# Output offsets by broadcast DMAs, a sum moved to VectorE, and zero products in the layers of an eight-core kernel

## The chip, the cores and the metric

The kernel runs on the eight cores of one Trainium2 chip, two dies of four cores (cores 0 to 3 and 4 to 7). Each core computes one sequence of the batch by itself; all weights are repeated on every core, and no core talks to another. The metric is the device time of the slowest core in microseconds, the median of several executions. Engines are named PE (TensorE, matrix products; PEld is its weight load), DVE (VectorE), ACT (ScalarE), POOL (GpSimd) and SP (SyncE, which here only issues DMAs). Each engine runs its own list of instructions in order; semaphores order the engines against each other.

## The reference, cut to what matters

`x` has 512 tokens of 128 channels per core. Four blocks follow one another, each inside `x = x + layernorm(block(layernorm(x)))`:

```python
# block 1: six layers (DEPTH = 6, 8 heads of 16)
for i in range(DEPTH):
    xn = layernorm(x, ln1_w[i], ln1_b[i])
    q, k, v = xn @ wq[i], xn @ wk[i], xn @ wv[i]            # by heads
    attn = softmax(q, over channels) @ (softmax(k, over tokens).T @ v)
    x = attn @ wo[i] + bo[i] + x                            # bo: the output offsets
    xn = layernorm(x, ln2_w[i], ln2_b[i])
    x = leaky(xn @ w1[i]) @ w2[i] + x
# block 2: squared-relu FFN, then a count of spikes over five steps
# block 3: long convolution along the tokens by FFT, y = irfft(rfft(u) * rfft(k))
# block 4: gated channel mix with the shifted stream
```

The layer norms remove means, so the kernel keeps the stream centred, and the offset `bo[i]` enters with its own mean removed. Block 3 is done with real and imaginary parts as matrices: the product of two spectra is `re = re*kre - im*kim` and `im = re*kim + im*kre`.

## The kernel before, in words

A core keeps the stream as channels by tokens in `XS` (128 x 512) and cuts the 512 tokens into two halves of 256. A half of a layer is an item `i`; item `i` belongs to layer `i // 2` and half `i % 2`. Nearly every 128 x 256 product on PE in float32 is one source call and shows in the trace as two matmul rows. The weights of all layers are loaded in the first 30 us by a list of DMAs on the SP queue, one per layer, and the tail's weights behind them.

One layer goes like this. ACT squares the stream (`square1`), PE forms the variance with a matrix of 1/128 (`variance1`, L328), ACT makes the reciprocal root (`root1`), DVE scales (`normal1`), POOL applies the norm's weights (`affine`, L633, tile XA). PE forms keys (`keys`, L332, with the folded weights KF that POOL makes in `fold_attention`), `queries` and `values`; the softmaxes run on ACT, DVE and POOL; `weights_turn` and `queries_turn` are transposes; `context` (L359) multiplies values and keys. DVE masks the context, PE multiplies it with the output weights (`merge`, L368), DVE makes of it MM with the gain and the output bias BM (`merged`, L1026), and `attend` (L377) applies MM to the queries. DVE adds the residual, then come `variance2`, four `hidden` products, `scaled` on DVE, `leaky` on ACT and four `second` products, for each half.

The output offsets: the row `bo` (3 KB, all six layers) is loaded into one partition by an ACT-queue DMA. PE turns it into columns with twelve small matmul rows (`offsets_turn`, L316), ACT scales them by 1/8 into BOT (`offsets_copy`), and per layer PE multiplies a broadcast column with the centring matrix (`output_bias`, L322), whose result ACT copies to BM (`output_bias_copy`).

Other work around the change. `hidden_bias_product(l, f)` (L305) is a product with one column; four make the bias of the hidden layer and use the same PSUM bank as `output_bias`, so they wait for each other's copies. `centre(l)` on POOL (L609) takes the row means out of the output and second weights; it waits for two row sums by DVE (`row_sums`, L968). `exponents`, `coefficients` (POOL), `decay`, `powers` (DVE, ACT) and `kernel_slices` (PE) prepare the convolution kernel of block 3 between the layers' work. `warm(n)` (L281) issues n products of a zero tile, 128 x 512 in bfloat16, into a scratch bank; nobody reads them.

The tail's spectral part: `transform(g)` on PE for two groups g, then `products(g)` and `spectra(g)` on DVE (L1148). For group 0 the imaginary sum is made on POOL (`imaginary`, L665), for group 1 on DVE. `inverse` (L485) waits for them, `back_even` and `back_odd` on DVE combine, and `project_out` (L495) follows. `stream_turn` (L502) are four transposes of the stream that stand on PE between the transforms and the inverse products.

The order of work on every engine is a list written out by hand at the end of each engine's block; where the lists put a call is all that sets its place.

Of the kernel before, what the change touches and what calls it, by code (L numbers as in the profile page):

```python
# [102 lines left out]
def build(nc, x, layers, bo, dp, bins_, early, ssm, tail, out):  # L103
    ctx = ExitStack()
    with ctx:
# [6 lines left out]
        BO = sb("BO", LAYERS * P, rows=1)  # L112
# [27 lines left out]
        WSUM, BOT = sb("WSUM", 1 + FB), sb("BOT", LAYERS)  # L140
# [78 lines left out]
        def kernel_target(a, m):  # L219
# [3 lines left out]
            "bo_in early_in ssm_in late_in zero_set ones_set x_var x_ln x_rs x_cen xln_T xs_ready xc_T xc_ready "  # L223
            "k_f w1_f cb_ps bias_out wo_sum wo_c bo_T bo_c bm_ps bm_out "
# [5 lines left out]
            "t_sq t_var t_lv t_rs x1 fh_ps f_relu fh fy_ps ym spk cnt_ps x2 u_ps u_sum bands f_ps pr spectra imaginary inv_ps "  # L230
# [3 lines left out]
        s["x_in"] = [ctx.enter_context(nc.semaphore(f"x_in{h}")) for h in range(HALVES)]  # L234
        s["attn_in"] = ctx.enter_context(nc.semaphore("attn_in"))
# [14 lines left out]
        def _(sp):  # L250
# [16 lines left out]
        def _(pe):  # L267
# [30 lines left out]
            def input_centred_turn(h):  # L298
                pe.wait_ge(s["x_cen"], h + 1)
                if h == 0:  # L300
                    pe.wait_ge(s["bm_out"], 2)
                transposes(half(pPREP, h), half(XCT, h)).then_inc(s["xc_T"], 1)


            def hidden_bias_product(l, f):  # L305
                if f == 0:
                    weights_in(l)
                    if l == 0:
                        pe.wait_ge(s["bo_c"], 1)
                    if l:  # L310
                        pe.wait_ge(s["bm_out"], l)
# [3 lines left out]

            def offsets_turn():  # L316
                pe.wait_ge(s["bo_in"], 16)
                for l in range(LAYERS):
                    last = mm(pPREP[:, l:l + 1], BO[0:1, l * P:(l + 1) * P], ONE[0:1, :])
                last.then_inc(s["bo_T"], 1)  # L320

            def output_bias(l):  # L322
                pe.wait_ge(s["bias_out"], l + 1)
                pe.wait_ge(s["bo_c"], 1)
                mm(pPREP[:, P:2 * P], BOT[:, l:l + 1].broadcast_to([P, P]), CENT).then_inc(s["bm_ps"], 1)

# [88 lines left out]
            def spectrum(unit):  # L415
                part, k = divmod(unit, TILES)
                if unit == 0:
                    pe.wait_ge(s["late_in"], 32)
                    pe.wait_ge(s["kv"], 3)
                    pe.wait_ge(s["bm_out"], LAYERS)  # L420
# [112 lines left out]

            start(); warm(1); warm(1); warm(1); input_turn(0); warm(1); warm(1); input_turn(1); warm(1); warm(1)
            warm(1); variance1(0); keys(0); variance1(1); keys(1); offsets_turn(); warm(1); queries(0); values(0)
            queries(1); values(1); weights_turn(0); weights_turn(1); hidden_bias_product(0, 0)
            hidden_bias_product(0, 1); hidden_bias_product(0, 2); hidden_bias_product(0, 3); context(0); context(1)
            output_bias(0); queries_turn(0); warm(1); merge(0); hidden_bias_product(1, 0); hidden_bias_product(1, 1)
            queries_turn(1); attend(0); hidden_bias_product(1, 2); hidden_bias_product(1, 3); attend(1); hidden(0, 0)
            hidden(0, 1); hidden(1, 0); variance2(0); variance2(1); hidden(1, 2); hidden(0, 2); hidden(0, 3)  # L540
            hidden(1, 1); hidden(1, 3); second(0, 0); second(0, 1); second(0, 2); second(0, 3); second(1, 0)
            second(1, 1); second(1, 2); second(1, 3); output_bias(1); variance1(2); keys(2); variance1(3); keys(3)
            input_centred_turn(0); input_centred_turn(1); warm(1); warm(1); warm(1); warm(1); queries(2); values(2)
            weights_turn(2); queries(3); values(3); weights_turn(3); hidden_bias_product(2, 0); context(2)
            hidden_bias_product(2, 1); context(3); hidden_bias_product(2, 2); hidden_bias_product(2, 3)
            queries_turn(2); merge(1); queries_turn(3); output_bias(2); attend(2); attend(3); warm(1); hidden(2, 0)
            hidden(2, 2); variance2(2); variance2(3); hidden(2, 1); hidden(2, 3); hidden(3, 0); hidden(3, 2)
            hidden(3, 1); hidden(3, 3); second(2, 0); second(2, 1); second(2, 2); second(2, 3); second(3, 0)
            second(3, 1); second(3, 2); second(3, 3); variance1(4); keys(4); keys(5); variance1(5)
            hidden_bias_product(3, 0); hidden_bias_product(3, 1); hidden_bias_product(3, 2); hidden_bias_product(3, 3)  # L550
# [385 lines left out]
        def _(dve):  # L936
# [211 lines left out]
            def spectra(g):  # L1148
# [3 lines left out]
                if g:  # L1152
                    last = tt(im, im, blocks(PR, g), ALU.add)
# [194 lines left out]
```

## Time and profile before

| | |
|---|---|
| time, median of 2 runs | 185.44 us (185.42 to 185.47) |
| time of the profiled execution | 185.15 us |
| its span, slowest core (core 5) | 183.0 us |
| spans, cores 0 to 7 | 183.0, 182.4, 163.9, 164.1, 182.8, 183.0, 163.6, 164.2 us |
| mean granted PE clock, cores 0 to 7 | 0.840, 0.839, 1.000, 1.000, 0.842, 0.842, 1.000, 1.000 |
| busy on core 5 | PE 176.4, PEld 143.0, ACT 107.8, DVE 102.7, POOL 42.5 us |
| DMA | 9.12 MB, nearly all in the first 31 us |

The span runs from the first to the last instruction of a core; the time also holds what lies around it, 2.15 us here. The granted clock is the share of TensorE's full clock that the chip's throttle let through. A row of the order of time gives the start in us from the start of the span, the busy time, engine, source line, operation, output and inputs, shapes and count; rows of the same kind in succession are merged. Matmuls are pipelined and their ends are modelled, so the start of the next row tells more than the busy time. Line 269 is the helper of all matmuls, line 273 that of all transposes, so tiles tell what a row is: ONE,BO is `offsets_turn`, CONST,BOT `output_bias`, SQ,MEAN a variance, XS,KF keys, LAYER,XA queries and values, ET,VS context, LAYER,CT merge, QS,MM attend, XS,W1F hidden, HL,LAYER second, ZERO a zero product, LAYER with one column a hidden-bias product.

### The profile page before, as it was taken

How to read it: one execution, taken by the hardware profiler on the slowest of the kernel's cores; microseconds unless marked ns; L12 is line 12 of the kernel's file. 1: busy time of each engine (PE TensorE's matmuls, PEld its weight loads, DVE VectorE, ACT ScalarE, POOL GpSimd, SP SyncE). 2: the span in 40 equal slices, each digit the busy share in tenths (PEclk: the TensorE clock that was granted, in tenths of full speed). 3: DMA queues.
4: the chain of work that ended last, by engine and by line, in shares of the span. 5: the costliest groups of instructions: out<-in, count | busy, mean ns of one | idle time of the engine just before them, and what ended most of it. 6: DMA issues, size and time to landing. Idle time of an engine off the chain costs nothing.

```text
span 183.0 us, 2930 instructions; the slowest of 8 cores (163.6 to 183.0 us)
## 1 busy us (share of the span) xinstructions
PE 176.4 (96%) x959; PEld 143.0 (78%) x959; DVE 102.7 (56%) x336; ACT 107.8 (59%) x306; POOL 42.5 (23%) x77
## 2 busy tenths in 40 slices
PE   7999999999999999999999999999999998989993
PEld 2489887978888787978888787968888798865681
DVE  0667385736165563744456463857646646958244
ACT  2575799589454595657475585648558372023472
POOL 1027951649144331210022301220000000500000
PEclk9999998888888888888888888888888888888888
DMA  4999994000000000000000000000000000000001
GB/s 126 265 325 320 359 351 155 0 4 0 0 2 0 4 0 0 2 0 5 0 0 0 4 0 0 0 0 4 2 0 2 0 4 0 0 0 0 4 0 57
DMA packets 2691, 9.12 MB, mean 50 GB/s; under 512 B 242, under 2 KB 1651, under 8 KB 2548
## 3 DMA queue, kind: packets, MB, share of 16 engines
q1 hardware_dynamic: 2530, 8.67, 14.7%
q10 hardware_dynamic: 146, 0.27, 0.4%
q8 instruction: 8, 0.13, 0.3%
q14 instruction: 7, 0.06, 0.1%
HBM read 8.67 MB, written 0.26 MB: 49 GB/s over the span
## 4 chain that ended last, share of the span: by engine, by line
PE 91%; DVE 5%; ACT 1%; issue 1%; POOL 0%; DVEq 0%
PE PS L269 87%; PE PS L273 4%; DVE IST L1218 0%; POOL QN L646 0%; DVE E L1128 0%; ACT LV L691 0%; DVE GMV L1221 0%; DVE ET L1111 0%; DVE KN L1108 0%; DVE QMX L1005 0%; ACT RS L691 0%; DVE FLY L1066 0%; DVE W1F L1167 0%; DVE QD L1010 0%; ACT XP L694 0%
## 5 line engine op out<-in xcount | busy, mean ns | idle before, releaser
L269 PE MATMUL PS<-XS,W1F 128*128 128x256 f32 x96 | 27.3, 431 | 0.3
L269 PE MATMUL PS<-HL,LAYER 128*128 128x256 f32 x96 | 25.8, 427 | 0.0
L269 PEld LDWEIGHTS PS<-XS,W1F 128*128 128x128 f32 x96 | 20.2, 216 | 5.8 <-issue 2.5
L269 PEld LDWEIGHTS PS<-HL,LAYER 128*128 128x128 f32 x96 | 20.8, 217 | 3.6
L269 PE MATMUL PS<-SQ,MEAN 128*128 128x256 f32 x60 | 20.1, 438 | 0.0
L269 PE MATMUL PS<-ZERO 128*128 128x512 bf16 x57 | 18.5, 472 | 1.2 <-DVE ZERO L946 1.2
L691 ACT ACTIVATE SQ<-XS 128x256 f32<-128x256 f32 x26 | 10.7, 414 | 13.5 <-DVE XS L1047 9.4
L691 ACT ACTIVATE LV<-PS,EPSC 128x256 f32<-128x256 f32 x28 | 13.2, 470 | 7.4 <-PE PS L269 7.0
L640 POOL TENSOR_SCALAR XA<-XN,LAYER 128x256 f32<-128x256 f32 x12 | 6.6, 554 | 40.2 <-DVE XN L994 40.2
L269 PE MATMUL PS<-LAYER,XA 128*128 128x128 f32 x96 | 14.9, 306 | 0.0
L269 PEld LDWEIGHTS PS<-SQ,MEAN 128*128 128x128 f32 x60 | 12.2, 216 | 3.4 <-ACT SQ L691 1.5
L269 PEld LDWEIGHTS PS<-LAYER,XA 128*128 128x128 f32 x96 | 13.8, 218 | 0.5 <-issue 0.3
L269 PEld LDWEIGHTS PS<-ZERO 128*128 128x128 bf16 x57 | 6.6, 119 | 8.9 <-issue 7.3
L691 ACT ACTIVATE RS<-LV 128x256 f32<-128x256 f32 x30 | 12.5, 417 | 1.0
L1047 DVE TENSOR_TENSOR XS<-PS,XS 128x256 f32<-128x256 f32 x12 | 5.1, 425 | 12.4 <-PE PS L269 12.4
L1042 DVE TENSOR_TENSOR QD<-PS,RS 128x256 f32<-128x256 f32 x12 | 5.1, 423 | 12.2 <-PE PS L269 7.6
L646 POOL TENSOR_TENSOR QN<-QE,QRC 128x256 f32<-128x256 f32 x12 | 7.4, 620 | 10.3 <-DVE QRC L1016 9.9
L994 DVE TENSOR_TENSOR XN<-XS,RS 128x256 f32<-128x256 f32 x12 | 5.2, 433 | 8.0 <-ACT RS L691 7.9
L668 POOL TENSOR_TENSOR E<-E 128x256 f32<-128x256 f32 x1 | 1.0, 966 | 37.0 <-DVE E L1146 37.0
L269 PE MATMUL PS<-ET,VS 128*128 128x128 f32 x48 | 8.5, 318 | 0.0
L694 ACT ACTIVATE QS<-PS 128x256 f32<-128x256 f32 x12 | 4.6, 384 | 6.2 <-PE PS L273 6.0
L691 ACT ACTIVATE EK<-KN,NM 128x256 f32<-128x256 f32 x12 | 6.0, 500 | 3.7 <-DVE NM L989 3.7
(198 smaller groups left out, 361.4 us busy)
## 6 DMA issues: line engine op xcount, KB each, us to landing
LAYER<-in_layers SPq DMA_DIRECT2D x5, 770.0 KB, 12.4
LATE<-in_tail SPq DMA_DIRECT2D x1, 3137.5 KB, 22.8
LAYER<-in_layers SPq DMA_DIRECT2D x1, 576.0 KB, 6.5
XIN<-in_x SPq DMA_DIRECT2D x2, 128.0 KB, 4.5
CONST<-in_early ACTq DMA_DIRECT2D x1, 256.0 KB, 4.5
out<-QE SPq DMA_DIRECT2D x2, 128.0 KB, 1.9
LAYER<-in_layers SPq DMA_DIRECT2D x1, 194.0 KB, 4.8
STATE<-in_ssm SPq DMA_DIRECT2D x1, 128.0 KB
```

Source lines behind the costliest of these rows:

```text
L269: return nc.tensor.matmul(o, l, r, start=start, stop=stop, skip_group_check=True)
L273: last = nc.tensor.transpose(tile(o, j), tile(i, j), ID)
L640: ts(half(XA, h), half(XN, h), LAYER[l][:, LN:LN + 1], LAYER[l][:, LN + 1:LN + 2], ALU.mult, ALU.add).then_inc(s["xa"], 1)
L646: tt(heads(half(QN, h)), heads(half(QE, h)), QRC[:, a].unsqueeze(2).broadcast_to([P, TILES * HEADS // 2, DH]), ALU.mult).then_inc(s["q_nrm ...
L668: tt(im, im, blocks(PR, g), ALU.add).then_inc(s["imaginary"], 1)
L691: return nc.scalar.activation(o, i, f, **k)
L694: return nc.scalar.activation(o, i, ACT.Copy)
L994: tt(half(XN, h), half(XS, h), half(RS[0], h), ALU.mult).then_inc(s["xn"], 1)
L1042: tt(half(HB[f], h), hidden_part(h, f), half(RS[1], h), ALU.mult).then_inc(s["hb"], 1)
L1047: tt(half(XS, h), left(A[h]), half(XS, h), ALU.add).then_inc(s["resid2"], 1)
```

## The change

**Offsets.** BO becomes 128 partitions wide. SP loads layer 0's offsets by a DMA that repeats the 512-byte row on all partitions (64 KB), behind the convolution's inputs and ahead of layer 1's weights, and the other five layers' (320 KB) right behind layer 1's weights. The DMA on the ACT queue goes. DVE sums each layer's offsets along the row (`offset_sums`, two calls, for layer 0 and for the five others), POOL divides by 128 (`offset_means`) and makes BM with one small operation per layer (`output_bias`, now on POOL). `offsets_turn`, `output_bias` on PE and both ACT copies go; the waits on `bm_out` and `bo_c` on PE become waits on `bias_out`.

**Imaginary sum.** `imaginary` on POOL goes; `spectra(g)` on DVE makes both sums for both groups.

**Zero products.** `idle_query(i)` waits for the copied key weights of item i, `idle_key(i)` for the residual of item i - 2; each then writes a product of zeros, 128 x 256 in bfloat16, into the half bank that the following real product will overwrite. There are 24 of the first (four in each layer) and 10 of the second (two in each layer from layer 1 on). The number of `warm` products is the same (57 with 512 columns); some stand elsewhere.

**Orders.** All five lists are written anew. What moves, beside the above: in layer 0 the hidden-bias products stand ahead of the queries; later, one or two hidden-bias products of a layer stand between `merge` and `attend` or between the two `attend`. In layer 1 two of the four zero products of 512 columns ahead of the queries go; layer 2 has five there instead of three. DVE's `decay` moves from ahead of layer 0's query maxima to between the row sums of layer 1. POOL makes `exponents(0)` to `exponents(2)` and `fold_first(2)` between `centre(1)` and `fold_attention(1)`. In the tail, `stream_turn` moves behind the inverse products, `last_copy` on ACT moves up, and two zero products move from ahead of `gated_centre` to behind it.

```diff
-        BO = sb("BO", LAYERS * P, rows=1)
+        BO = sb("BO", LAYERS * P)
...
+            sp.dma_start(BO[:, 0:P], bo[:, 0:P].broadcast_to([P, P])).then_inc(s["bo_in"][0], 16)
             for l in range(1, LAYERS):
                 sp.dma_start(LAYER[l][:, :], layers[l]).then_inc(s["w_in"][l], 16)
+                if l == 1:
+                    sp.dma_start(BO[:, P:], bo[:, P:].broadcast_to([P, (LAYERS - 1) * P])).then_inc(s["bo_in"][1], 16)
...
+            def idle_query(i):
+                pe.wait_ge(s["et"], i + 1)
+                mm(left(B[i % 2]), ZERO[:, 0:P], ZERO[:, 0:HALF])
+
+            def idle_key(i):
+                pe.wait_ge(s["resid2"], i - 1)
+                mm(left(A[i % 2]), ZERO[:, 0:P], ZERO[:, 0:HALF])
...
-            def offsets_turn():
-                pe.wait_ge(s["bo_in"], 16)
-                for l in range(LAYERS):
-                    last = mm(pPREP[:, l:l + 1], BO[0:1, l * P:(l + 1) * P], ONE[0:1, :])
-                last.then_inc(s["bo_T"], 1)
-
-            def output_bias(l):
-                pe.wait_ge(s["bias_out"], l + 1)
-                pe.wait_ge(s["bo_c"], 1)
-                mm(pPREP[:, P:2 * P], BOT[:, l:l + 1].broadcast_to([P, P]), CENT).then_inc(s["bm_ps"], 1)
...
-                if blk % 2 == 0:
-                    pe.wait_ge(s["imaginary"], 1)
...
# PE, front
-            warm(1); variance1(0); keys(0); variance1(1); keys(1); offsets_turn(); warm(1); queries(0); values(0)
+            start(); warm(1); warm(1); warm(1); input_turn(0); warm(1); input_turn(1); warm(1); keys(0); variance1(0)
+            warm(1); variance1(1); keys(1); hidden_bias_product(0, 0); hidden_bias_product(0, 1)
+            hidden_bias_product(0, 2); hidden_bias_product(0, 3); warm(1); warm(1); queries(0); values(0)
...
# PE, layer 4, from its residual to its attend
-            second(7, 1); second(7, 2); second(7, 3); hidden_bias_product(5, 0); variance1(8); keys(8); variance1(9)
-            keys(9); kernel_slices(4); kernel_slices(5); queries(8); values(8); weights_turn(8); queries(9)
-            weights_turn(9); values(9); hidden_bias_product(5, 1); context(8); hidden_bias_product(5, 2); context(9)
-            hidden_bias_product(5, 3); queries_turn(8); merge(4); output_bias(5); queries_turn(9); attend(8)
-            attend(9); hidden(8, 0); hidden(8, 2); variance2(8); variance2(9); hidden(8, 1); hidden(8, 3)
+            second(7, 0); second(7, 1); second(7, 2); second(7, 3); idle_key(8); variance1(8); keys(8); idle_key(9)
+            variance1(9); keys(9); kernel_slices(4); kernel_slices(5); queries(8); values(8); weights_turn(8)
+            queries(9); weights_turn(9); values(9); hidden_bias_product(5, 0); context(8); context(9)
+            hidden_bias_product(5, 1); hidden_bias_product(5, 2); idle_query(8); queries_turn(8); merge(4)
+            hidden_bias_product(5, 3); queries_turn(9); idle_query(9); idle_query(8); attend(8); idle_query(9)
+            attend(9); hidden(8, 0); hidden(8, 1); variance2(8); hidden(8, 2); variance2(9); hidden(9, 0)
...
# POOL
+            def offset_means(part):
+                pool.wait_ge(s["bo_sum"], part + 1)
+                first, end = ((0, 1), (1, LAYERS))[part]
+                part_done(ts(BOSUM[:, first:end], BOSUM[:, first:end], 1.0 / P, 0.0, ALU.mult, ALU.add))
+
+            def output_bias(l):
+                ts(BM[l][:, :], BO[:, l * P:(l + 1) * P], BOSUM[:, l:l + 1], 1.0 / HEADS, ALU.subtract, ALU.mult).then_inc(s["bm_out"], 1)
...
-            constants(); fold_attention(0); affine(0); affine(1); joint_sum(0); centre(0); queries_scale(0)
-            queries_scale(1); exponents(0); fold_first(0); fold_first(1); exponents(1); centre(1); fold_attention(1)
-            exponents(2); fold_first(2); fold_first(3); affine(2); affine(3); joint_sum(1); exponents(3)
+            constants(); fold_attention(0); affine(0); affine(1); centre(0); joint_sum(0); offset_means(0)
+            output_bias(0); queries_scale(0); queries_scale(1); fold_first(0); fold_first(1); centre(1)
+            offset_means(1); exponents(0); fold_first(2); exponents(1); exponents(2); fold_attention(1)
+            fold_attention(2); fold_attention(3); affine(2); affine(3); exponents(3); joint_sum(1); output_bias(1)
...
# DVE
+            def offset_sums(part):
+                dve.wait_ge(s["bo_in"][part], 16)
+                first, end = ((0, 1), (1, LAYERS))[part]
+                nc.vector.tensor_reduce(BOSUM[:, first:end], tiles(BO[:, first * P:end * P]), AX.X, ALU.add).then_inc(s["bo_sum"], 1)
...
-                last = tt(re, re, blocks(PI, g), ALU.subtract)
-                if g:
-                    last = tt(im, im, blocks(PR, g), ALU.add)
-                last.then_inc(s["spectra"], 1)
+                tt(re, re, blocks(PI, g), ALU.subtract)
+                tt(im, im, blocks(PR, g), ALU.add).then_inc(s["spectra"], 1)
...
-            residual1(0); residual1(1); row_sums(1, 0); row_sums(1, 1); scaled(0, 0); scaled(0, 1); scaled(0, 2)
+            residual1(0); residual1(1); row_sums(1, 0); offset_sums(1); decay(); row_sums(1, 1); scaled(0, 0)
...
# PE, tail
-            transform(1); stream_turn(0); stream_turn(1); inverse(2); inverse(0); inverse(3); inverse(1)
-            offset_product(1); offset_product(0); project_out(0); project_out(1); warm(6); warm(3); warm(1); warm(7)
+            spectrum(6); spectrum(7); spectrum(8); transform(0); transform(1); inverse(2); inverse(0); inverse(3)
+            inverse(1); offset_product(0); stream_turn(0); stream_turn(1); offset_product(1); project_out(0)
```

## Rows read from the trace of the kernel before

**Rows 1.** Spans and mean granted TensorE clock of two cores of the second die.

```profile
core 5: 183.0 us, clock 0.842
core 6: 163.6 us, clock 1.000
```

**Rows 2.** Stretches of core 5: length, busy by engine (instructions), granted clock, DMA, GB/s.

```profile
7.00:28.00 21.00, 21.00 (x131) 18.17 (x130) 14.00 (x46) 15.74 (x47) 11.46 (x17) 1.00 1.02 334
...
81.00:101.80 20.80, 20.66 (x125) 17.43 (x125) 10.67 (x33) 13.02 (x36) 2.54 (x5) 0.81 0.01 2
```

**Rows 3.** PE in order of time, core 5, tail: the burst of zero products.

```profile
165.75 4.90 PE L269 MATMUL PS<-ZERO 128*128 128x512 bf16 x18
```

**Rows 4.** PE in order of time, core 5, layer 4 from merge to hidden.

```profile
98.70 0.31 PE L269 MATMUL PS<-LAYER 128*128 128x1 f32 x2
98.87 0.47 PE L273 MATMUL PS<-CONST,QN 128*128 128x128 f32 x2
99.26 0.56 PE L269 MATMUL PS<-LAYER,CT 128*128 128x128 f32 x2
99.64 0.44 PE L269 MATMUL PS<-CONST,BOT 128*128 128x128 f32 x2
99.91 0.43 PE L273 MATMUL PS<-CONST,QN 128*128 128x128 f32 x2
100.36 1.34 PE L269 MATMUL PS<-QS,MM 128*128 128x256 f32 x4
101.78 1.31 PE L269 MATMUL PS<-XS,W1F 128*128 128x256 f32 x4
```

**Rows 5.** PE in order of time, core 5, front: offsets' turn and first queries.

```profile
11.00 1.49 PE L269 MATMUL PS<-ONE,BO 1*128 1x1 f32 x12
...
12.66 1.95 PE L269 MATMUL PS<-LAYER,XA 128*128 128x128 f32 x16
```

**Rows 6.** POOL in order of time, core 5, layers 0 and 1.

```profile
11.38 0.55 POOL L640 TENSOR_SCALAR XA<-XN,LAYER 128x256 f32<-128x256 f32 x1 [4.43 <-DVE XN L994]
...
21.55 1.25 POOL L614 TENSOR_TENSOR LAYER<-LAYER,WSUM 128x640 f32<-128x640 f32 x1
22.79 0.37 POOL L603 TENSOR_SCALAR KF<-LAYER 128x128 f32<-128x128 f32 x1
23.12 1.05 POOL L620 TENSOR_TENSOR E<-LA,CONST 128x512 f32<-128x512 f32 x1
24.14 1.36 POOL L607 TENSOR_SCALAR W1F<-LAYER 128x512 f32<-128x512 f32 x2
30.06 0.55 POOL L640 TENSOR_SCALAR XA<-XN,LAYER 128x256 f32<-128x256 f32 x1 [4.55 <-DVE XN L994]
```

**Rows 7.** PE in order of time, core 5, start of layer 1.

```profile
28.18 0.64 PE L269 MATMUL PS<-XS,KF 128*128 128x256 f32 x2
...
30.35 1.23 PE L269 MATMUL PS<-ZERO 128*128 128x512 bf16 x4
31.40 1.24 PE L269 MATMUL PS<-LAYER,XA 128*128 128x128 f32 x8
```

**Rows 8.** DVE in order of time, core 5, row sums and first scaling of layer 0.

```profile
20.30 0.87 DVE L974 TENSOR_REDUCE WSUM<-LAYER 128x2 f32<-128x256 f32 x2
22.71 0.42 DVE L1042 TENSOR_TENSOR QD<-PS,RS 128x256 f32<-128x256 f32 x1 [1.54 <-ACT RS L691]
```

**Rows 9.** Groups of DVE instructions: busy us, mean ns of one, idle before.

```profile
L1058 DVE TENSOR_TENSOR CDM<-STATE,CDB 64x64 f32<-64x64 f32 x2 | 0.4, 220 | 0.0
```

**Rows 10.** All engines in order of time, core 5, spectral part of the tail.

```profile
157.06 0.42 DVE L1151 TENSOR_TENSOR E<-E 128x256 f32<-128x256 f32 x1
157.10 0.97 POOL L668 TENSOR_TENSOR E<-E 128x256 f32<-128x256 f32 x1 [37.01 <-DVE E L1146]
...
158.21 4.46 PE L269 MATMUL PS<-LATE,E 128*128 128x256 f32 x16
...
164.57 1.35 PE L269 MATMUL PS<-LATE,E 128*128 128x128 f32 x8 [0.85 <-DVE E L1172]
```

More of the change, by code:

```diff
@@ L234, in build @@
         s["x_in"] = [ctx.enter_context(nc.semaphore(f"x_in{h}")) for h in range(HALVES)]
+        s["bo_in"] = [ctx.enter_context(nc.semaphore(f"bo_in{part}")) for part in range(2)]
         s["attn_in"] = ctx.enter_context(nc.semaphore("attn_in"))
@@ L539, in _ @@
[L539 to L548, printed above, removed]
@@ new lines, in _ @@
+            weights_turn(0); queries(1); weights_turn(1); values(1); context(0); hidden_bias_product(1, 0)
+            hidden_bias_product(1, 1); idle_query(1); context(1); hidden_bias_product(1, 2); warm(1); queries_turn(0)
+            merge(0); idle_query(0); queries_turn(1); hidden_bias_product(1, 3); idle_query(0); attend(0)
+            idle_query(1); attend(1); warm(1); hidden(0, 0); hidden(0, 2); hidden(0, 1); variance2(0); variance2(1)
+            hidden(1, 0); hidden(1, 2); hidden(0, 3); hidden(1, 1); hidden(1, 3); second(0, 0); second(0, 1)
@@ new lines, in _ @@
+            second(0, 2); second(0, 3); second(1, 0); second(1, 1); second(1, 2); second(1, 3); idle_key(2)
+            variance1(2); keys(2); idle_key(3); variance1(3); keys(3); input_centred_turn(0); input_centred_turn(1)
+            warm(1); warm(1); queries(2); hidden_bias_product(2, 0); values(2); weights_turn(2); queries(3)
+            weights_turn(3); values(3); hidden_bias_product(2, 1); context(2); hidden_bias_product(2, 2)
+            idle_query(2); context(3); hidden_bias_product(2, 3); idle_query(2); queries_turn(2); merge(1)
@@ new lines, in _ @@
+            queries_turn(3); warm(1); idle_query(3); attend(2); idle_query(3); attend(3); hidden(2, 0); hidden(2, 2)
+            variance2(2); variance2(3); hidden(3, 0); hidden(2, 1); hidden(2, 3); hidden(3, 2); hidden(3, 1)
+            hidden(3, 3); second(2, 0); second(2, 1); second(2, 2); second(2, 3); second(3, 0); second(3, 1)
+            second(3, 2); second(3, 3); idle_key(4); warm(1); variance1(4); hidden_bias_product(3, 0); idle_key(5)
+            warm(1); variance1(5); keys(4); warm(1); keys(5); warm(2); values(4); queries(4); queries(5); values(5)
@@ new lines, in _ @@
+            weights_turn(4); weights_turn(5); kernel_slices(0); idle_query(4); context(4); context(5)
+            kernel_slices(1); queries_turn(4); merge(2); idle_query(5); hidden_bias_product(3, 1); queries_turn(5)
+            idle_query(4); attend(4); hidden_bias_product(3, 2); idle_query(5); attend(5); hidden(4, 0); hidden(4, 2)
+            variance2(4); variance2(5); hidden(5, 0); hidden(4, 1); hidden(4, 3); hidden(5, 1); hidden(5, 2)
+            hidden(5, 3); second(4, 0); second(4, 1); second(4, 2); second(4, 3); second(5, 0); second(5, 1)
@@ new lines, in _ @@
+            second(5, 2); second(5, 3); hidden_bias_product(3, 3); idle_key(6); variance1(6); keys(6); idle_key(7)
+            variance1(7); keys(7); kernel_slices(2); kernel_slices(3); queries(6); values(6); weights_turn(6)
+            queries(7); weights_turn(7); values(7); hidden_bias_product(4, 0); hidden_bias_product(4, 1)
+            idle_query(6); context(6); context(7); queries_turn(6); merge(3); hidden_bias_product(4, 2); idle_query(6)
+            queries_turn(7); idle_query(7); attend(6); hidden_bias_product(4, 3); idle_query(7); attend(7)
@@ new lines, in _ @@
+            keys(10); idle_key(11); variance1(11); keys(11); kernel_slices(6); kernel_slices(7); queries(10)
+            values(10); weights_turn(10); queries(11); weights_turn(11); values(11); context(10); context(11)
+            idle_query(10); queries_turn(10); merge(5); idle_query(11); queries_turn(11); idle_query(10); attend(10)
+            idle_query(11); attend(11); hidden(10, 0); hidden(10, 2); hidden(10, 1); variance2(10); variance2(11)
+            hidden(11, 2); hidden(11, 0); hidden(10, 3); hidden(11, 1); hidden(11, 3); second(10, 0); second(10, 1)
@@ L1262, in _ @@
[L1262 to L1265 removed]
+            normal1(0); keys_scale(0); keys_scale(1); normal1(1); queries_max(0); queries_shift(0); offset_sums(0)
```

212 lines of the change are left out of this document (89 added, 123 removed).

## Prediction

> **What bounds the kernel now.** I began with the spans of the cores. By the table of spans above, four cores end near 164 us and four near 183 us, and the slowest counts. The two kinds lie side by side: core 5 has a mean clock of 0.842, core 6 of the same die 1.000 [rows 1]. The table of stretches tells when: on core 5 the clock is 1.00 up to 28 us and 0.81 from there, between its two levels of 2.4 and 1.2 GHz, and from the hidden products of layer 3 to those of layer 4 TensorE is busy 20.66 of 20.80 us [rows 2]. So on the cores that decide, the layers are TensorE's own time: a product put in costs its length, unless it stands where TensorE waits anyway. The third view is therefore TensorE's order of time on core 5, read for those waits.
>
> Prices at 0.81. Eighteen zero products of 512 columns take 4.90 us in the burst of the tail [rows 3]: 0.27 us each, so 0.13 us for 256 columns and 0.22 us for 512 at full clock. A hidden-bias pair takes 98.87 - 98.70 = 0.17 us, the output-bias product 99.91 - 99.64 = 0.27 us [rows 4].
>
> **The wait that covers.** In layer 4 `merge` starts at 99.26 and `attend` at 100.36, 1.10 us later, because VectorE must make MM in between. In it lie now merge 0.38, output bias 0.27 and two transposes 0.27: 0.92 us, so 0.18 us is empty [rows 4]. Taking the output bias away there is worth nothing: the empty part grows. The new order puts a hidden-bias pair (0.17) and two zero products (0.27) in its place: 1.09 us, just inside. From `attend` to `hidden` it is 101.78 - 100.36 = 1.42 us against 1.17 us of products, so one zero product between the two attends fits as well; where a hidden-bias pair joins it (layers 2 and 3) it is some 0.05 us over. So three of the four `idle_query` of a layer are costed at nothing. Their cover is VectorE's MM and residual; without it each costs 0.13 us.
>
> **What is not covered.** Layer by layer, against today's filling. Layer 1: two `idle_query` stand ahead of the query transposes, where TensorE is full: +0.27. Layer 2: two `idle_key` and one `idle_query` +0.40, five 512-column zero products for three +0.54, one hidden-bias pair for four -0.51: +0.43. Layers 3 and 4: +0.40, less one pair that moves into a covered wait, -0.17: +0.23 each. Layer 5: +0.40, of which its waits for the second half's squares may hide all; with no pairs to fill them I take half, 0.20. Sum +1.36 us. Bounds: nothing if waits take all, 30 x 0.13 + 0.03 = 3.9 us if none does. I stay near the lower end since the covering waits have rows and the uncovered places are counted in full. The waits that the zero products add (for the copied weights, for an older residual) are met before TensorE gets there; behind them stand only what they precede.
>
> **The front.** Until layer 0's first query TensorE spends 12.66 - 11.00 = 1.66 us on the offsets' turn and one zero product [rows 5], while the input XA was ready at 11.38 + 0.55 = 11.93 [rows 6]. Now four pairs (0.14 each at full clock) and two zero products take 1.0 us: the query starts near 12.0, 0.65 us sooner. VectorE's `decay` also leaves the front of the query maxima. In layer 0's later part the output bias goes and its zero products stand in waits, so I carry 0.65 to 0.75 us on. Ahead of layer 1's first query (31.40) stand four zero products from 30.35, though XA was ready at 30.06 + 0.55 = 30.61 [rows 6, 7]: they overrun by 0.79 us. Two leave (-0.53); the output bias (-0.22) and two `idle_key` (+0.22) cancel. That would be 1.2 us in all.
>
> Part of it meets a new wait. VectorE now does `offset_sums(1)` and `decay` between the two row sums of layer 1. Those row sums read 640 columns in 0.87 us, so 0.87 us is the price of the offset sums too; the four products of decay at 0.22 us make 0.88 [rows 8, 9]. The second row sum ends, by residual1(1) at some 19.5 us instead of 20.4, near 22.1 us instead of 21.2. It is in time for the scaling (22.71 less 0.8, [rows 8]), but GpSimd's centring waits for it, and only behind that stand the means (0.20), three exponents at 1.05, a fold at 0.68 and the fold of the keys at 0.37 [rows 6]. With the centring's own 0.2 + 1.25 this is 5.8 us: the keys' weights are ready at 27.9 us, where now they are ready at 23.16. TensorE would like to start `keys(2)` 0.7 us before today's 28.18 [rows 7], so it stands some 0.4 us, and variance and keys of the second half queue behind. I take 1.2 - 0.35 = 0.85 us gain; bounds 0 (another 0.85 us late on VectorE or GpSimd) and 1.2.
>
> The offsets' DMAs bring 64 KB ahead of layer 1's weights and 320 KB behind them. At the 334 GB/s of the loading stretch [rows 2] that delays layer 1 by 0.2 us and the later ones by 1.2 us; SP issues two more before those, and ACT one fewer. Layer 1's weights are first used after 15 us, the others many us later, and the tail's after 120: I cost this at nothing, with 0.2 us as upper bound; were layer 1 late, `hidden_bias_product(1, 0)` would hold `context(1)`. GpSimd's six small output-bias products lie in its idle stretches; the first stands ahead of `queries_scale(0)`, and 0.2 + 0.4 us fits before the query sums are there.
>
> **The tail.** The first inverse product starts at 158.21, right after GpSimd's imaginary sum (157.10 + 0.97 = 158.07). On VectorE the same sum follows the real one (157.06 + 0.42) and lasts about as long, so inputs stand at 157.9: -0.2 us. Products for the second group start a little later on VectorE (0.1 us) and finish no later, as they wait for TensorE today. The four transposes that filled this gap go into the 0.85 us in which TensorE waits before 164.57 [rows 10]. Bounds 0 and -0.3. The new place of the spiking products, the earlier residual copies and the last zero products are costed at nothing: their inputs are older than they, and VectorE's gate product, not TensorE, sets the end.
>
> **Sum.** +1.36 - 0.85 - 0.20 = +0.3 us on the profiled execution: 183.0 + 0.3 of span, 185.15 + 0.3 of time. The median of the runs stands 0.3 us above that execution, so 185.44 + 0.3 = about **185.7 us**: no change that a measurement tells, which here is about 2% (3.7 us).
>
> **Rivals.** *The zero products are paid* (0.16): MM and the residual come no later than now, yet each zero product delays the load of the weights behind it, or the hidden-bias pair and both products overfill the 1.10 us. Then layers cost up to 3.9 us instead of 1.36: 188.2 us, and 189.0 without the front's gain. It decides from a merge-to-attend time over 1.10 us; TensorE's full stretch speaks for it, the 0.18 and 0.25 us of emptiness against. *GpSimd's chain is the new bound at layer 1* (0.14): keys' weights a us later than 27.9 eat the front whole: 186.5 to 187 us. The length of the chain speaks for it; that GpSimd was idle from 25.5 to 30.06 against [rows 6]. *The waits take nearly all* (0.18): layers +0.3, front -1.2, tail -0.3: 184.2 us. *The clock is released* (0.08): products of zeros lower the load in the stretch where the limit on cores 0, 1, 4 and 5 sets in; at 1.000 they would run like core 6, 163.6 + 2.15 = 165.8 us; a release of a third of the way would give 179. Against it: zero products stand in today's order by the dozen, and all four cores fell to 0.81 regardless [rows 1, 2]. The Trainium skill (TensorE: Matmul & The Clock Gate, Part 1) says that a peak-current limit takes a whole die to 13/16 once three of its cores run dense products, and that all-zero operands do not trip it. 13/16 is the 0.81 of the rows, but the rows show half of each die, not all of it; by that rule the fourth rival would be the likeliest, by the rows it is not.
>
> **Chances.** The forecast, 184.7 to 186.5 us, 0.44; the rivals as given. The range of 183.2 to 188.6 us takes in the forecast, the two mild rivals and most of the first, and leaves out the release and the far end. Faster by over 2% (under 181.7): the release and a little for what I have not seen, 0.10. Slower by over 2% (over 189.2): the first two rivals together, or a limit that sets in earlier, 0.11. Within: 0.79.
>
> **What would show it.** In the changed profile: first query of layer 0 near 12.0 us; `keys(2)` starting right behind the keys' fold near 27.9; merge to attend still 1.1 us and attend to hidden 1.4 in layers 3 to 5; layers 3 and 4 some 0.2 us longer than those 20.8; the first inverse product 0.4 us behind its transform, not 0.8; clock 0.81 on four cores. A clock of 1.00 on core 5, a merge-to-attend time of 1.3 us, or GpSimd as releaser of TensorE beyond layer 1 would prove me wrong.

## The result, and the profile after

The changed kernel takes 185.82 us in the median of 11 runs, the kernel before 185.36 us in 10 runs beside it. The ratio of the comparison is nevertheless 0.907, interval 0.904 to 0.910, because three of the changed kernel's 14 listed executions (168.12, 168.14 and 168.32 us) had no core with a mean clock under 0.99, and the ratio sets these alone against the 185 us of the kernel before. The other eleven took 185.2 to 186.5 us. So there are two numbers to explain, 185.8 and 168.3, and the forecast of 185.7 us foresaw the first and not the second.

The profiled execution is one of the three. The table of spans, cores 4 to 6, and the table of stretches of core 4 (length, busy by engine, granted clock, DMA share, GB/s) answer to [rows 1, 2]:

```profile
core 4: 166.5 us, clock 0.993
core 5: 165.8 us, clock 0.997
core 6: 165.7 us, clock 0.997
```

```profile
7.00:28.00 21.00, 20.52 (x119) 16.22 (x118) 14.23 (x44) 14.50 (x41) 11.79 (x20) 1.00 0.99 316
82.00:100.00 18.00, 17.93 (x130) 15.00 (x128) 10.57 (x33) 12.36 (x33) 3.75 (x8) 1.00 0.00 1
```

No core falls to 0.81. But the cores are no faster than the unthrottled ones of before: 165.0 to 166.5 us here, 163.6 to 164.2 us there. The whole gain of these executions is the clock's; at equal clock the change loses 1.5 to 2 us (165.8 against 164.0 us in the median of these cores). What it did to the order is in the start of the layers. The first query and the start of layer 1, TensorE (PE) and GpSimd (POOL) in order of time, answer to [rows 5, 6, 7]:

```profile
11.54 0.59 PE L273 MATMUL PS<-ZERO 128*128 128x512 bf16 x2
11.99 0.38 PE L273 MATMUL PS<-LAYER,XA 128*128 128x128 f32 x1
...
27.30 0.60 PE L273 MATMUL PS<-SQ,MEAN 128*128 128x256 f32 x2
28.07 0.70 PE L273 MATMUL PS<-XS,KF 128*128 128x256 f32 x2 [0.17 <-POOL KF L602]
```

```profile
23.92 1.05 POOL L627 TENSOR_TENSOR E<-LA,CONST 128x512 f32<-128x512 f32 x1
24.95 0.69 POOL L606 TENSOR_SCALAR W1F<-LAYER 128x512 f32<-128x512 f32 x1
25.61 2.06 POOL L627 TENSOR_TENSOR E<-LA,CONST 128x512 f32<-128x512 f32 x2
27.64 1.07 POOL L602 TENSOR_SCALAR KF<-LAYER 128x128 f32<-128x128 f32 x3
```

The first query starts at 11.99, and `keys(2)` stands behind the exponents and the keys' fold, as the prediction has both.

The end is where the loss lies. SyncE's wait for the output's landing, first in the changed kernel (core 4), then in the kernel before (core 6), as waited for, total, times, longest:

```profile
SPq L105 <- DMA out<-QE: 3.2, 1, 3.2
```

```profile
SPq L105 <- DMA out<-QE: 1.6, 1, 1.6
```

and the DMA queues of the changed kernel's last 4.5 us (packets, MB, share of 16 engines):

```profile
q1 hardware_dynamic: 544, 0.26, 19.4%
q14 instruction: 1, 0.01, 2.1%
```

Inside the output's transfer lies one packet of instruction code, 8 KB from 163.80, and it takes 1.5 us. On all 24 cores of three traces of this kernel it starts 1.2 to 1.3 us after VectorE's last instruction ends. One of the output's 32 completions is then later than all others, by 1.2 to 1.7 us in this execution, and by about as long as the packet takes: 0.58 us where it takes 0.51 us (core 2 of a_again), 2.07 us where it takes 2.04 us (core 3 of a_third). In the kernel before, a packet of this size on the same queue comes 1.6 us after the end (165.21 on core 6, end 163.60), and the last two completions lie within 0.04 us of each other on every core.

### The profile page after: what moved, and what is told of

It is laid out like the page before. It is cut to its first block, busy times and chain, and to the rows that moved or that the text cites. A ratio compares the mean times of both kernels' runs of the same rounds, so it can differ in the third digit from the quotient of the medians.

```text
span 166.5 us, 2942 instructions; the slowest of 8 cores (165.0 to 166.5 us)
## 1 busy us (share of the span) xinstructions
PE 156.1 (94%) x964; PEld 123.5 (74%) x969; DVE 103.0 (62%) x339; ACT 105.8 (64%) x299; POOL 45.8 (28%) x84
## 4 chain that ended last, share of the span: by engine, by line
PE 68%; DVE 14%; POOL 6%; ACT 5%; issue 3%; DVEq 0%; POOLq 0%
PE PS L273 64%; PE PS L277 4%; POOL E L627 2%; POOL LAYER L613 2%; ACT LV L694 1%; ACT RS L694 1%; POOL QN L653 1%; DVE IST L1174 1%; ACT E L694 1%; DVE QD L1007 1%; DVE QMX L1002 1%; DVE WSUM L966 1%; ACT ULV L694 1%; DVE E L1149 1%; ACT SQ L694 0%
## 5 line engine op out<-in xcount | busy, mean ns | idle before, releaser
L273 PE MATMUL PS<-ZERO 128*128 128x512 bf16 (+1 forms) x86 | 25.0, 376 | 1.3 <-DVE ZERO L938 1.2
L273 PE MATMUL PS<-XS,W1F 128*128 128x256 f32 x96 | 23.3, 384 | 0.2
L273 PE MATMUL PS<-HL,LAYER 128*128 128x256 f32 x96 | 22.0, 381 | 0.0
L273 PEld LDWEIGHTS PS<-XS,W1F 128*128 128x128 f32 x96 | 17.7, 190 | 4.4 <-issue 2.2
L273 PEld LDWEIGHTS PS<-HL,LAYER 128*128 128x128 f32 x96 | 17.9, 190 | 2.9 <-ACT HL L694 0.4
L273 PE MATMUL PS<-SQ,MEAN 128*128 128x256 f32 x60 | 17.5, 387 | 0.2
L273 PEld LDWEIGHTS PS<-ZERO 128*128 128x128 bf16 x91 | 10.4, 117 | 8.4 <-issue 3.9
L273 PEld LDWEIGHTS PS<-SQ,MEAN 128*128 128x128 f32 x60 | 10.3, 190 | 3.2 <-ACT SQ L694 1.5
L1044 DVE TENSOR_TENSOR XS<-PS,XS 128x256 f32<-128x256 f32 x12 | 5.1, 424 | 9.6 <-PE PS L273 9.6
L1032 DVE TENSOR_TENSOR XS<-PS,XS 128x256 f32<-128x256 f32 x12 | 5.1, 425 | 4.9 <-PE PS L273 4.5
L613 POOL TENSOR_TENSOR LAYER<-LAYER,WSUM 128x640 f32<-128x640 f32 x6 | 7.5, 1257 | 0.5
```

The source lines that it names most:

```text
L273: return nc.tensor.matmul(o, l, r, start=start, stop=stop, skip_group_check=True)
L613: tt(tiles(weights), tiles(weights), WSUM[:, 0:blocks].unsqueeze(2).broadcast_to([P, blocks, P]), ALU.subtract).then_inc(s["wo_c"], 1)
L1032: tt(half(XS, h), left(B[h]), half(XS, h), ALU.add).then_inc(s["resid1"], 1)
L1044: tt(half(XS, h), left(A[h]), half(XS, h), ALU.add).then_inc(s["resid2"], 1)
```

## The experiments

Theory A: something in the change, its zero products above all, keeps the clock up. Rival C: whether the clock falls is a matter of chip and execution, and the change moves it little. Then two theories of what brings the fall: D, the loading of the weights lies over dense products ahead of 27 us; Z, the density of real products alone. F is the code packet at the end.

Each run lists span and mean clock of all cores, for the kernel before beside it too. Cores fall in pairs (0 and 1, 2 and 3, 4 and 5, 6 and 7); "slow pairs" counts pairs of cores with a core under 0.95, "whole" the executions without one. Most slow cores have a mean of 0.836 to 0.842, which at a span of 183 us is 0.8125 (printed as 0.81 in the rows) from about 27 us on. In the table "later" marks a second comparison on chip 2, and (before) or (after) a run of one of the two kernels as it is.

| chip | kernel | executions | whole | slow pairs | median us |
|---|---|---|---|---|---|
| first comparison | before | 10 | 0 | not listed | 185.36 |
| first comparison | after | 14 | 3 | 17 of 56 | 185.82 |
| 2 | before | 17 | 0 | 54 of 68 | 185.51 |
| 2 | b_same (before) | 11 | 0 | 30 of 44 | 185.52 |
| 2 | a_noidle | 13 | 0 | 36 of 52 | 185.32 |
| 2 | b_idle | 8 | 0 | 24 of 32 | 186.79 |
| 2 | a_kf | 7 | 0 | 19 of 28 | 185.77 |
| 2, later | before | 10 | 0 | 29 of 40 | 185.54 |
| 2, later | a_same (after) | 8 | 0 | 19 of 32 | 186.04 |
| 2, later | b_late | 6 | 6 | 0 of 24 | 167.26 |
| 2, later | b_zeros | 5 | 4 | 2 of 20 | 170.56 |
| 2, later | a_late | 5 | 5 | 0 of 20 | 168.23 |
| 0 | before | 23 | 6 | 28 of 92 | 185.00 |
| 0 | a_again (after) | 7 | 4 | 4 of 28 | 168.52 |
| 0 | a_best | 12 | 12 | 0 of 48 | 166.49 |
| 0 | b_dve3 | 6 | 5 | 2 of 24 | 168.53 |
| 0 | b_load3 | 13 | 10 | 3 of 52 | 167.11 |
| 14 | before | 20 | 20 | 0 of 80 | 167.32 |
| 14 | a_third (after) | 9 | 8 | 1 of 36 | 168.81 |
| 14 | a_noidle2 | 12 | 12 | 0 of 48 | 168.39 |

**The kernel before, repeated (b_same).** 

> The kernel before, unchanged, to count on which cores the clock falls. In the changed kernel's 14 listed executions 17 of 56 pairs of cores fell to 0.84 of mean clock and 3 executions had no such pair (168 us). Theory A (something in the change keeps the clock up): here every execution has at least one slow pair, most have two or more, all times 185.0 to 185.8 us. Rival C (chance: each pair falls about 3 times in 10 whatever the kernel): here too about a fifth of the executions have no slow pair and take about 166 us.

On chip 2 every execution has a slow pair, as theory A wants. But the place on the chip counts: in the 28 executions of this kernel here, pairs (0,1) and (2,3) fell in all 28, (4,5) in 17 and (6,7) in 11. Chance counts too: pair (6,7) fell in 1 of 11 executions of b_same and in 10 of 17 of the same kernel beside it, and the shares of slow pairs of these two sets, 68% and 79%, differ by 11 points. A difference of that size between two kernels shows nothing.

**The zero products taken out of the change (a_noidle)**: `idle_query(..)` and `idle_key(..)` struck from TensorE's list.

> The changed kernel without its 34 zero products of 256 columns in the layers; all else of the change stays, with GpSimd's late weights for the keys of layer 1 (TensorE waits for them near 27 us). Theory A1 (the 34 zero products keep the clock up): at least one slow pair in every execution, 183 to 185 us. Theory A2 (the wait near 27 us, where the clock of the kernel before falls, keeps it up): about as many pairs stay up as in the changed kernel, a fifth of the executions or more near 167 to 168 us. On cores at full clock both expect 164.5 to 166 us of span, as the zero products stand in waits there.

No whole execution; but in this comparison no other kernel had one either, and the changed kernel has none on this chip (a_same below), so it tells nothing of A1. What it does give is the price at 0.81. On core 0, from the first input transposes to the first centring product of the tail's end (CONST,E), 168.09 us here and 169.01 us in a_same: 0.92 us for 34 products, 0.027 us each.

**The zero products alone (b_idle)**: the same 34 put into the list of the kernel before.

> The kernel before with only the 34 zero products, at the places that they have in the changed kernel; no wait near 27 us, offsets and imaginary sum as before. Theory A1: slow pairs become as rare as in the changed kernel (about 3 in 10), some executions at 166 to 167 us. Theory A2: at least one slow pair in every execution, about 186 to 188 us there (the products cost up to 0.13 us each on slow cores). On full-clock cores 163.6 to 165 us of span.

24 of 32 pairs fell, no execution was whole: the zero products alone do not keep the clock up here. A1 loses on this chip, where the changed kernel has no whole execution either. They cost 1.28 us of time, less than 0.04 us each.

**The wait near 27 us taken out (a_kf).**

```diff
-            output_bias(0); queries_scale(0); queries_scale(1); fold_first(0); fold_first(1); centre(1)
-            offset_means(1); exponents(0); fold_first(2); exponents(1); exponents(2); fold_attention(1)
+            output_bias(0); queries_scale(0); queries_scale(1); fold_first(0); fold_attention(1); fold_first(1); centre(1)
+            offset_means(1); exponents(0); fold_first(2); exponents(1); exponents(2)
```

> The changed kernel with one move on GpSimd: the fold of layer 1's keys stands before the centring and the exponents, so that TensorE should not wait for it near 27 us. Theory A2: the clock falls again in every execution, as before. Theory A1: slow pairs stay at about 3 in 10. Both: on full-clock cores layer 1 is 18.0 us instead of 18.47, and the span 0.4 to 0.6 us shorter than the 165.0 to 166.5 of the changed kernel.

Slow pairs as in a_noidle (19 of 28 against 36 of 52): A2 has no support, with the same reserve. On its full-clock core 5, layer 1 (first hidden product to first hidden product) takes 18.19 us; the changed kernel's core 5 takes 18.48. The wait cost 0.29 us of the 0.47 by which layer 1 is longer than on core 6 of the kernel before (18.01).

**The load taken away from the dense products (b_late, a_late).**

```diff
+            sp.wait_ge(s["resid2"], 6)
             sp.dma_start(LATE[:, :], tail).then_inc(s["late_in"], 16)
```

> The kernel before with the tail's weights (3.1 MB, the last third of the loading) held back on SP's queue until the residuals of layer 2 are there (about 63 us). Theory D (the clock falls at 26 to 28 us because the loading at 334 GB/s lies on top of dense products, which happens only there): no pair falls at 27 us; a few may fall when the load comes, at 65 to 75 us (mean clock 0.89); time 166 to 168 us, or about 177 us with a late fall. Rival Z (the products alone decide, and their response takes that long): falls at 26 to 28 us as often as in the kernel before, 185.5 us.

> The changed kernel with the tail's weights held back in the same way. Theory D: no fall at 27 us, 168 us in most executions. Rival Z: falls as often as in the changed kernel itself.

This speaks for D against Z, that is against the products alone. Not one of 44 pairs fell, where 29 of 40 fell in the kernel before beside them and 19 of 32 in the changed kernel. b_late takes 167.26 us, ratio 0.905 (0.896 to 0.914), and nothing of the change is in it. First core 5 of the kernel before at its fall, then core 0 of b_late (length, busy by engine, clock, DMA share, GB/s):

```profile
24.00:26.00 2.00, 2.00 (x11) 1.77 (x10) 1.49 (x5) 2.00 (x6) 1.50 (x3) 1.00 0.97 326
26.00:28.00 2.00, 2.00 (x12) 1.77 (x11) 1.48 (x6) 1.91 (x6) 0.00 (x0) 1.00 1.03 355
28.00:30.00 2.00, 2.00 (x10) 1.47 (x9) 1.03 (x4) 1.86 (x5) 0.00 (x0) 0.85 0.59 228
30.00:32.00 2.00, 2.00 (x13) 1.47 (x12) 1.20 (x6) 1.78 (x6) 0.78 (x2) 0.81 0.06 22
```

```profile
12.00:20.00 8.00, 7.95 (x62) 7.51 (x64) 5.53 (x21) 4.97 (x19) 5.93 (x10) 1.00 0.96 325
20.00:28.00 8.00, 8.00 (x39) 6.94 (x38) 5.43 (x18) 7.33 (x19) 5.01 (x7) 1.00 0.04 15
28.00:64.00 36.00, 35.42 (x225) 29.90 (x227) 21.29 (x65) 27.13 (x77) 18.08 (x25) 1.00 0.00 1
64.00:68.00 4.00, 3.90 (x47) 3.02 (x46) 2.17 (x8) 2.48 (x6) 0.56 (x1) 1.00 0.72 207
68.00:72.00 4.00, 4.00 (x35) 3.72 (x34) 3.21 (x10) 2.78 (x11) 1.72 (x4) 1.00 0.91 307
```

TensorE is as full in both from 20 to 28 us. Only the load differs, 326 to 355 GB/s against 15, and the clock stays. The fall that D allowed at 64 to 76 us did not come.

**The products thinned instead (b_zeros)**: `warm(1)` ahead of each `hidden` and `second` of layer 0.

> The kernel before with a zero product of 512 columns ahead of each of the 16 hidden and second products of layer 0, which thins the dense stretch from 18.5 us on; it costs 16 x 0.216 = 3.5 us. Theory Z (the density of real products on TensorE ahead of 27 us decides): no pair falls before 30 us; the fall either comes a layer later (about 20 us of pitch further on, mean clock 0.86) or stays out (167 to 168 us of span). Theory D: falls at 26 to 29 us as often as before, 188 to 189 us.

18 of 20 pairs stayed up with the load as before, 356 GB/s on core 0:

```profile
20.00:28.00 8.00, 7.95 (x38) 6.03 (x38) 3.92 (x11) 6.06 (x15) 5.10 (x7) 1.00 1.06 356
```

The median is 170.56 us; the one other execution, at 191.82 us, lost two pairs. So density counts too: load and dense work together bring the fall, and taking away part of either prevents most of it. What of the density counts stays open, because the zero products thin the other engines' work with the real products: VectorE is busy for 3.92 us and ScalarE for 6.06 us of these 8, against 5.43 and 7.33 in b_late's row. The zero products stood at a place that mattered here and cost 3.3 us (170.56 against b_late's 167.26); fewer of them were not tried. The Trainium skill (TensorE: Matmul & The Clock Gate, Part 1) says that all-zero operands do not trip the peak-current limit. This run agrees as far as it goes, as its zero products stand among real ones. The Trainium skill (the same part) also says that the limit takes the whole die. The measurement differs: in a_same, cores 4 and 5 stand at 0.836 and 0.840 and cores 6 and 7 of the same die at 1.000 and 0.995.

**The load put elsewhere, three times over (b_load3).**

```diff
-            sp.dma_start(LATE[:, :], tail).then_inc(s["late_in"], 16)
+            sp.wait_ge(s["resid2"], 4)
+            for n in range(3):
+                sp.dma_start(LATE[:, :], tail).then_inc(s["late_in"], 16)
+                sp.wait_ge(s["late_in"], 16 * (n + 1))
...
```

The three waits for these weights further on count to 64 instead of 32.

> The kernel before with the tail's weights held back until the residuals of layer 1 (about 45 us) and then loaded three times over, one after the other, so that some 30 us of dense products have a load under them; in b_late 10 us of such load at 65 to 76 us made no pair fall. Theory D2 (load and dense products together bring the fall, if they last long enough, as from 12 to 27 us in the kernel before): pairs (0,1) and (2,3) stay up at 27 us and fall between 55 and 80 us, mean clock 0.88 to 0.92, 176 to 179 us. Theory D1 (something else of the first 27 us is needed beside the load): no pair falls, 167 us.

By the mean clocks no pair fell at 27 us. Three of 52 fell later: a mean clock of 0.881 on spans of 177.2 us means, as an estimate, 0.119 x 177.2 / 0.1875 = 113 us at 0.8125, so from about 65 us. In the profiled execution, which kept its clock, the moved load runs at 251 GB/s from 60 to 65 us and at 336 from 65 to 70. That is D2 in kind; no trace of a fall was kept. The count is small because this chip lets only 28 of 92 pairs fall with the kernel before, and pair (0,1), which D2 named, did not fall.

**The code packet (b_dve3, a_best).** b_dve3 is b_late with three memsets of one column on VectorE, early in layer 0. a_best is a_late and a_kf together, less four waits of VectorE (`x2_tm`, `x3_tm`) that follow from ScalarE's order.

> b_late (the kernel before with the tail's weights held back) with three one-column memsets more on VectorE, early in layer 0, where it is idle. Theory F: VectorE's code crosses the same 8 KB boundary as in the changed kernel, so the end comes 1.2 to 1.7 us later: 168.5 us against 167.1, and the fetch stands inside the output. Rival (the changed kernel's output is slow for another reason): 167.1 to 167.3 us.

> The changed kernel with the tail's weights held back (as in a_late), the fold of layer 1's keys early on GpSimd (as in a_kf), and without four waits of VectorE in the tail that ScalarE's order already implies. Theory F (the last 8 KB of VectorE's code are fetched 1.6 us after its last instruction where the kernel before fetches them past the end, and the fetch delays one of the 32 completions of the output by 1.2 to 1.7 us): with four instructions fewer the fetch lies behind the end again, the stretch from the last centring to the end falls from 7.5 to 5.8 us. With 0.3 us less wait at layer 1: 168.2 - 1.7 - 0.3 = about 166.2 us, ahead of b_late's 167.1. Rival (the output is slow for another reason): 167.9 us.

Both as theory F says. SyncE's wait for the output on core 0, b_dve3, then a_best:

```profile
SPq L105 <- DMA out<-QE: 3.0, 1, 3.0
```

```profile
SPq L105 <- DMA out<-QE: 1.5, 1, 1.5
```

b_dve3 has the packet in its output (q14 instruction: 1), a_best has none. VectorE's list, waits counted, has 441 instructions in the traces of the kernel before and 440 in a_best's, where the packet comes behind the end, and 444 in those of the changed kernel and of b_dve3, where it comes inside the output. Three instructions whose result nobody reads cost 1.4 us: the whole executions have a median of 168.50 us, against 167.07 in b_load3's on the same chip and 167.26 in b_late's on chip 2. a_best takes 166.49 us and was whole in 12 of 12. The six whole executions of the kernel before beside it took 166.93 to 167.14: ratio 0.997 (0.995 to 0.999), a small gain that the interval tells and that is no verdict at 2%. The median of all 23 of the kernel before is 185.00.

One execution of b_dve3, at 190.22 us, lost two pairs although its load was held back. So the held-back load makes a fall rare and does not rule it out: 2 of 116 pairs in b_late, a_late, b_dve3 and a_best together. No trace of that execution was kept.

**The changed kernel again (a_same, a_again, a_third), and without zero products (a_noidle2).**

> The changed kernel, unchanged, beside 15 or so executions of the kernel before on the same chip. On chip 2, pairs (0,1) and (2,3) fell in every execution of all four kernels tried, changed or not, and pairs (4,5) and (6,7) fell in 28 of 56 cases with the kernel before, 8 to 10 of 26 or so with the variants. Theory A (the change keeps the clock up): clearly fewer slow pairs here than in the kernel before on the same chip. Theory C (each pair of each chip has its own chance of falling, which the change moves little): the share of slow pairs within 15 points of the kernel before's, pair by pair. Spans at full clock 165.0 to 166.5 us, slow cores 183 to 185 us.

> The changed kernel once more, for the share of slow pairs. So far on chip 2, pairs (4,5) and (6,7) fell in 37 of 76 cases with the kernel before and in 4 of 16 with the changed one. Theory A (the change lowers the chance of a fall, by its zero products): again about a quarter, and clearly under the kernel before in the same call. Theory C: about half, as in the kernel before.

> The changed kernel a third time, for the share of slow pairs against the kernel before in the same call (so far 19 of 32 against 29 of 40, and 4 of 28 against 28 of 92). Theory A (the change lowers the chance of a fall): again at least 10 points lower. Theory C (chance and chip alone): no lower.

> The changed kernel without its 34 zero products, on the same chip as a_third. If the zero products are what lowers the chance of a fall: a share of slow pairs like the kernel before's, over a_third's by 10 points or more. If not: like a_third's. Its span at full clock within 0.3 us of a_third's, at the low clock 0.9 us shorter.

On chip 0 the kernel before is whole in 6 of 23 executions, on chip 14 in all 20. There its time is 167.32 us and the changed kernel's 168.81: ratio 1.0081 (1.0051 to 1.0111), slower clear of the noise and too little for a verdict at 2%. So C carries most of it: a time near 167 us needs nothing of the change. Whether the change makes a fall somewhat rarer stays open: 19 of 32 against 29 of 40, and 4 of 28 against 28 of 92, lean that way, 1 of 36 against 0 of 80 the other, the same kernel differs from itself by 11 points, and the first comparison (3 whole of 14 against none in 10 runs) may be chance. a_noidle2 could not tell the zero products' share, as nothing falls on that chip; it is 0.4 us faster than a_third.

## Why the prediction was wrong, point by point

The step that failed is **the clock**, in the first part and in the fourth rival. "On the cores that decide, the layers are TensorE's own time" took 0.81 as a fixed property of the program, from one profile and two times of 185.4 us. The rival of the release got 0.08 because "zero products stand in today's order by the dozen, and all four cores fell to 0.81 regardless". That argues from one execution on one chip, and looks only at the products; the load of 334 GB/s stood in the same row [rows 2], up to the very moment of the fall, and was read as bandwidth alone. The rival was near in its time (165.8 us against the whole executions' 168.3, of which the longer landing of the output is 1.6) and its mechanism does not hold for the change's own zero products: b_idle has all 34 and no release. Sixteen wider ones, all of them ahead of the fall, did bring one in most executions, at 3.3 us (b_zeros). What the runs showed in its place: load and dense work together bring the fall, on some pairs of some chips always, on others never, and a time of 167 to 169 us comes with either kernel wherever it stays out. Why it stayed out in three of the changed kernel's first 14 executions and in none of the 10 beside them remains open; chance would do.

At the low clock the sum can be tested by itself. Starts on core 0 at 0.81, b_same and a_same, both on chip 2:

| start of | b_same | a_same | stretch before it: change | predicted |
|---|---|---|---|---|
| input transposes | 7.47 | 7.37 | | |
| hidden, layer 0 | 19.68 | 18.88 | -0.70 | -0.65 to -0.75 |
| hidden, layer 5 | 122.33 | 121.74 | +0.21 | +1.36 - 0.10 |
| last centring | 177.56 | 176.38 | -0.59 | -0.20 |
| end | 183.21 | 183.91 | +1.88 | 0 |

The sum is +0.8 us against +0.3, and the times 186.04 against 185.54. It came out near by luck: layers and tail came out 1.4 us below the forecast, the end 1.9 us above it.

*Front*: right in size and mechanism. `keys(2)` waits for GpSimd, 28.07 against 27.9 predicted; a_kf prices the wait at 0.29 us at full clock, 0.4 predicted. One term put at nothing was not nothing: GpSimd's first output bias takes 0.72 us instead of 0.4, so the first half's queries are scaled from 15.69 us though the reciprocals of their sums stood at 15.37, and TensorE waits 0.37 us for them (core 0 of a_same).

*Layers*: over-sized. From hidden to hidden the five layers change by +0.04, +0.06, +0.18, -0.14 and +0.07 us. The 34 products cost 0.92 us by a_noidle, not the 1.67 us that I had for those counted as uncovered; that TensorE had more short waits than the two I read is the likely reason, which no run shows by itself. What else changed in the layers came to 0.21 - 0.92 = -0.71 us, where the forecast has -0.41 to -0.51. The covers that I named held. Merge to attend in layer 4 on that core:

```profile
98.90 0.44 PE L273 MATMUL PS<-LAYER,CT 128*128 128x128 f32 x2
99.17 0.31 PE L273 MATMUL PS<-LAYER 128*128 128x1 f32 x2
99.34 0.47 PE L277 MATMUL PS<-CONST,QN 128*128 128x128 f32 x2
99.64 0.44 PE L273 MATMUL PS<-ZERO 128*128 128x256 bf16 x2
99.90 0.80 PE L273 MATMUL PS<-QS,MM 128*128 128x256 f32 x2
```

It is 1.00 us where [rows 4] have 1.10: the second transposes stand 0.44 us behind the merge and no longer 0.65, so the output bias may not have been free there, as I had it.

*Tail*: right in mechanism, under-sized. The imaginary sum on VectorE and the first inverse product:

```profile
156.66 0.42 DVE L1148 TENSOR_TENSOR E<-E 128x256 f32<-128x256 f32 x1
157.00 0.42 DVE L1149 TENSOR_TENSOR E<-E 128x256 f32<-128x256 f32 x1
```

```profile
157.47 3.21 PE L273 MATMUL PS<-LATE,E 128*128 128x256 f32 x11 [0.17 <-DVE E L1149]
```

The inverse starts 0.47 us behind the last transform's start instead of 0.82 (b_same), a gain of 0.35; a further 0.23 us came between it and the last centring. At full clock the same gap shrinks by as much, from 1.13 to 0.79 us, but the stretch from the inverse to the last centring grows from 16.63 to 16.95. So both kernels take 48.4 us there from layer 5's hidden to the last centring, and the gain reaches the end on slow cores only.

*End*: missed. No step counted VectorE's three more instructions (two offset sums and the imaginary sum) as code that is loaded. It is the largest term of all: of the 1.88 us, 1.62 lie behind VectorE's last instruction, in the output's landing.

The offsets' DMAs were costed at nothing, and no wait of TensorE for a DMA stands in the changed kernel's profile; but they lengthen the load that the clock answers to (326 GB/s still from 28 to 29 us on core 5, and 301 to 30 us, against 305 and 151 in the kernel before).

## What to carry to other kernels

Before pricing an edit on throttled cores, ask whether the throttle is part of the program at all: compare pairs of cores and several executions, and look at what else runs when the clock falls. Weights that are needed late should be loaded late: on chip 2, where the clock fell in every execution, holding 3.1 MB back to 63 us was worth 18 us, and on chip 0 it left 17 of 18 executions whole (b_dve3 and a_best), where 6 of 23 had been. And a few instructions more on one engine can move a code fetch into the output; compare the landing of the last transfer before blaming the order.

## What of the hardware was not expected

The clock falls by pairs of cores, at 26 to 29 us in every kept trace with a fall to 0.8125, and stays low to the end there; with the kernel before, pair (0,1) of chip 2 fell in 38 of 38 executions and no pair of chip 14 in 80 cases. A load of 10 us over dense products at 64 to 76 us (207 to 307 GB/s) let no pair of 44 fall, while the load up to 28 us did; why the early one weighs more is open. It is the longer one, and three loads in a row brought three falls of 52, but no run varies the length alone. And one 8 KB code packet beside a 256 KB output delays a single completion by up to 2.1 us.
